# Four output buffers and written-out sends, and the second attention's vector steps in a new order

## What was changed

`YT` becomes four buffers, one for each job of a group, and the semaphores of the sends go by these four. GpSimd's sends are written out without the loop and without the one-element adds. Before the first sends, half of the last sequence is scattered with the first job and one tile more with each of the next four. `aim` waits for the earlier send of the same buffer. In the second attention VectorE's list is put into a new order with nine drains, and in ScalarE's list `copy_x2`, `root_heads` and `roots` move.

```diff
-        YT = [sb(f"YT{u}", [P, ROWS // P, D]) for u in range(2)]
+        YT = [sb(f"YT{m}", [P, ROWS // P, D]) for m in range(UNROLL)]
...
-            def send_all(n):
-                def send_group(i):
-                    if natural(n, i):
-                        return
+            def send_all(n, between=None):
+                for i in range(LEAD[n], LEAD[n] + JOBS[0] // UNROLL):
                     for m in range(UNROLL):
                         u = m % 2
-                        wait_apart(g, s(f"b{n}_ysb{u}"), use(i, m) + 1, settle=(m == 0))
+                        if between is not None:
+                            between(UNROLL * i + m)
+                        g.wait_ge(s(f"b{n}_ysb{u}"), use(i, m) + 1)
                         for a_ in range(ROWS // P):
                             g.indirect_dma_start(ys[n], bass.IndirectOffsetOnAxis(spot[m][:, a_:a_ + 1], 0),
-                                                 YT[u][:, a_, :], None, bounds_check=2 * TOKENS - 1,
-                                                 oob_is_err=False).then_inc(s(f"b{n}_st{u}"), 16)
-                every_group(g, n, send_group)
-            for i in range(SEQS):
+                                                 YT[m][:, a_, :], None, bounds_check=2 * TOKENS - 1,
+                                                 oob_is_err=False).then_inc(s(f"b{n}_st{m}"), 16)
+            for i in range(SEQS - 1):
                 scatter(i)
-            send_all(0)
+            def last_sequence(job):
+                half = T // 2
+                if job <= half:
+                    scatter(SEQS - 1, range(half) if job == 0 else [half + job - 1])
+            send_all(0, last_sequence)
...
                     stage(1, features)
-                    stage(4, root_heads)
                     stage(2, high)
                     stage(1, squares)
                     stage(0, copy_z)
                     stage(-4, copy_logits)
+                    stage(-3, copy_x2)
+                    stage(4, root_heads)
                     stage(2, copy_q)
-                    stage(-3, copy_x2)
+                    roots()
                     stage(6, copy_x1)
                     stage(5, copy_qkv)
                     stage(-8, copy_sums)
-                    roots()
...
+                    stage(-1, add_attention)
+                    stage(3, newton_heads(0))
+                    stage(8, add_expert(0))
+                    routes(stage, 0)
+                    v.drain()
+                    stage(3, newton_heads(1))
+                    stage(8, add_expert(1))
+                    stage(2, product0a)
+                    inverse()
+                    routes(stage, 1)
+                    v.drain()
                     stage(3, newton_heads(2))
-                    stage(2, sum_k)
+                    newton_both(0)
+                    stage(2, product0b)
+                    routes(stage, 2)
+                    v.drain()
+                    stage(3, scale_heads)
+                    newton_both(1)
+                    routes(stage, 3)
+                    v.drain()
+                    stage(3, turn)
+                    newton_both(2)
+                    routes(stage, 4)
+                    v.drain()
+                    stage(3, add_turned)
+                    stage(-2, normalise2)
+                    stage(7, normalise1)
+                    stage(2, products)
+                    v.drain()
                     stage(4, sum_squares)
-                    inverse()
-                    routes(stage, 0)
-                    stage(-1, add_attention)
-                    stage(8, add_expert(0))
+                    stage(8, stats1)
+                    stage(3, sum_k)
                     v.drain()
-                    stage(8, add_expert(1))
-                    newton_both(0)
-                    routes(stage, 1)
                     stage(-1, stats2)
-                    stage(2, product0a)
-                    stage(3, scale_heads)
+                    stage(8, moments1)
+                    stage(0, new_state)
                     v.drain()
-                    stage(8, stats1)
-                    newton_both(1)
-                    routes(stage, 2)
                     stage(-1, moments2)
-                    stage(2, product0b)
                     stage(4, inverse_heads)
-                    stage(3, turn)
-                    v.drain()
-                    stage(8, moments1)
-                    routes(stage, 3)
-                    newton_both(2)
-                    stage(3, add_turned)
-                    stage(4, newton_heads(0))
-                    v.drain()
-                    routes(stage, 4)
-                    stage(4, newton_heads(1))
-                    stage(0, new_state)
-                    stage(7, normalise1)
-                    stage(-2, normalise2)
-                    stage(2, products)
                     v.drain()
```

More of the change, by code:

```diff
@@ L184, in program @@
                 s(f"{name}{n}")
-            for name in ("xt cols h sig act y ysb st", "xt cols h act y ysb st")[n].split():
+            for name in ("xt cols h sig act y ysb", "xt cols h act y ysb")[n].split():
                 for u in range(2):
@@ L188, in program @@
             for m in range(UNROLL):
+                s(f"b{n}_st{m}")
+            for m in range(UNROLL):
                 for name in "x w spot".split():
                     s(f"b{n}_{name}{m}")
-        words = [sb(f"word{n}", [1, 128]) for n in range(2)]
-        spots = itertools.count(1)
         block_ = ctx.enter_context(nc.Block())
[L196 to L204, removed]
         LAST = (JOBS[0] // UNROLL - 1, JOBS[1] // UNROLL - 1)
@@ L520, in _ @@
                 load_group(i)
-            for u in range(2):
-                sp.wait_ge(s(f"b0_st{u}"), 32 * (JOBS[0] // 2))
+            for m in range(UNROLL):
+                sp.wait_ge(s(f"b0_st{m}"), 32 * (JOBS[0] // UNROLL))
             def body(i):
@@ L559, in load_got_pair @@
                 if p == 0:
-                    for u in range(2):
-                        sp.wait_ge(s(f"b1_st{u}"), 32 * (JOBS[0] // 2))
+                    for m in range(UNROLL):
+                        sp.wait_ge(s(f"b1_st{m}"), 32 * (JOBS[0] // UNROLL))
                 if p >= 8:
@@ L596, in _ @@
             g.memset(vpad[:, :, :, :].rearrange("p t g c -> p (t g c)"), 0.0)
-            g.memset(words[1][:, :], 0.0)
             g.memset(pads[:, :, :], 0.0)
@@ L602, in _, with scatter @@
             g.drain()
-            def scatter(i):
+            def scatter(i, own=range(T)):
                 g.wait_ge(s("a0_idx"), i + 1)
-                for t in range(T * (i % 2), T * (i % 2) + T):
+                for t in own:
+                    t += T * (i % 2)
                     for c in range(2):
@@ L840, in _ @@
             v.memset(ones3[:, :], 1.0)
-            v.memset(words[0][:, :], 0.0)
             v.memset(eps1[:, :], EPS)
@@ L1014, in finish @@
                     v.wait_ge(s(f"b{n}_y{u}"), k + 1)
-                    sent = min(k - 2 * LEAD[n], JOBS[0] // 2) if isinstance(k, int) else k - 2 * LEAD[n]
-                    wait_earlier(v, s(f"b{n}_st{u}"), 32 * sent)
+                    sent = min(i - LEAD[n], JOBS[0] // UNROLL) if isinstance(i, int) else i - LEAD[n]
+                    wait_earlier(v, s(f"b{n}_st{m}"), 32 * sent)
                     bt = BT[0] if n == 0 else BT[m]
-                    v.tensor_tensor(YT[u][:, :, :], banks[6 + u][:, 0:ROWS].rearrange("p (a d) -> p a d", d=D),
+                    v.tensor_tensor(YT[m][:, :, :], banks[6 + u][:, 0:ROWS].rearrange("p (a d) -> p a d", d=D),
                                     bt[:, :].unsqueeze(1).broadcast_to([P, ROWS // P, D]), ALU.add)\
@@ L1024, in finish @@
                         v.drain()
-                        v.tensor_tensor(rows, rows, YT[u][:, :, :], ALU.add)
+                        v.tensor_tensor(rows, rows, YT[m][:, :, :], ALU.add)
                 def aim(i, m):
@@ L1031, in aim @@
                     v.wait_ge(s(f"b{n}_w{m}"), 16 * (1 + n) * (i + 1))
+                    wait_earlier(v, s(f"b{n}_st{m}"), 32 * (i - LEAD[n]))
                     v.scalar_tensor_tensor(spot[m][:, :], XT[m][:, :, D + 1], WT[m][:, (FF + 4, 2 * FF + 4)[n]:(FF + 5, 2 * FF + 5)[n]],
```

## The computation

```python
x = x + L0_attn(layernorm(x))            # linear attention, 16 heads of 8
x = x + L0_ffn(layernorm(x))             # 8 gated experts, top 2 of each token
# second attention: per-head rmsnorm, rotary embedding, squared scores, causal
q, k = rope(rmsnorm(q, norm_w)), rope(rmsnorm(k, norm_w))
scores = einsum('bqhd,bkhd->bhqk', q, k)
pattern = square(scores / D_HEAD) * tril(ones(S, S))
x = x + einsum('bhqk,bkhd->bqhd', pattern, v).reshape(B, S, D_MODEL) @ Wo.T
x = x + L1_ffn(layernorm(x))             # shared expert + 8 experts, top 2 of each token
```

## Baseline

| | before |
|---|---|
| time, median of 3 runs | 1567.71 us (1564.3 to 1573.17) |
| profiled execution: time / span | 1575.97 us / 1574.2 us |
| busy: TensorE / VectorE / ScalarE / GpSimd | 1313.9 / 1026.1 / 721.1 / 702.9 us |
| chain that ended last, largest shares | VectorE 37%, issue 25%, GpSimd 15%, TensorE 9% |

### Its profile

How to read it: one execution, slowest core, us unless ns; L and a number is a source line. 1 busy time by engine, 2 the same in 40 slices (tenths; PEclk the granted TensorE clock), 3 DMA queues, 4 the chain that set the end, 5 groups by cost and what they waited for, 6 DMA issues and landing times.

```text
span 1574.2 us, 40873 instructions
## 1 busy us (share of the span) xinstructions
PE 1313.9 (83%) x13792; PEld 1045.8 (66%) x13792; DVE 1026.1 (65%) x3847; ACT 721.1 (46%) x2207; POOL 702.9 (45%) x760
## 2 busy tenths in 40 slices
PE   4887886659998848898888888888878999999997
PEld 1555554448887725565656655565667999889887
DVE  5888877434554459999999999999742222222268
ACT  1322231112222227777777777777633444444443
POOL 1034554755666532222445444444670555555500
PEclk9999897779999968999999999999988999999999
DMA  4000111345665520011111111111187777777776
GB/s 140 4 29 28 40 40 37 111 142 141 164 161 142 141 59 7 24 26 27 40 44 38 43 40 41 40 40 32 37 219 182 221 230 224 212 216 215 208 198 174
DMA packets 151529, 163.63 MB, mean 104 GB/s; under 512 B 20019, under 2 KB 122299, under 8 KB 151378
## 3 DMA queue, kind: packets, MB, share of 16 engines
q1 hardware_dynamic: 133970, 127.79, 30.1%
q0 software_dynamic: 17408, 33.87, 6.3%
HBM read 116.96 MB, written 46.70 MB: 104 GB/s over the span
## 4 chain that ended last, share of the span: by engine, by line
DVE 37%; issue 25%; POOL 15%; PE 9%; DVEq 7%; POOLq 4%; ACT 2%; DMA 1%; SPq 0%
POOL ys L620 11%; DVE turned L1188 7%; POOLq L201 3%; DVE X L1144 2%; DVE WT L1208 2%; POOL xs L608 2%; PE bank L1355 2%; PE bank L1361 2%; POOL word L204 2%; DVE scaled L1191 2%; DVEq L1278 1%; DVE qk L1180 1%; DVEq L1250 1%; POOL xs L643 1%; DVE bn L1149 1%
## 5 line engine op out<-in xcount | busy, mean ns | idle before, releaser
L1398 PE MATMUL bank<-XC,WT 128*128 128x256 f32 x1408 | 345.6, 389 | 27.1 <-DVE XC L1050 26.9
L620 POOL DMA_INDIRECT ys<-YT,spot x288 | 285.3, 990 | 93.3 <-issue 93.3
L1398 PEld LDWEIGHTS bank<-XC,WT 128*128 128x128 f32 x1408 | 259.5, 194 | 64.1 <-DVE XC L1050 34.7
L1018 DVE TENSOR_TENSOR YT<-bank,BT 128x256 f32<-128x256 f32 x176 | 74.5, 423 | 325.1 <-DMA ys<-YT,spot 214.6
L674 ACT ACTIVATE HT<-bank,WT 128x256 f32<-128x256 f32 x416 | 174.3, 470 | 239.6 <-PE bank L1398 237.1
L635 POOL TENSOR_SCALAR_AFFINE_SELECT score<-score 128x2048 f32<-128x2048 f32 x64 | 129.5, 2024 | 305.7 <-ACT score L759 305.7
L1409 PEld LDWEIGHTS bank<-WT,HT 128*128 128x128 f32 x1664 | 202.0, 192 | 5.3
L608 POOL DMA_INDIRECT xs<-xn,idx x128 | 123.1, 962 | 183.3 <-DVE idx L364 144.8
L1409 PE MATMUL bank<-WT,HT 128*128 128x128 f32 x1664 | 202.4, 275 | 0.0
L672 ACT ACTIVATE SG<-bank,WT 128x256 f32<-128x256 f32 x144 | 60.4, 471 | 214.7 <-PE bank L1398 214.7
L643 POOL DMA_INDIRECT xs<-xn,idx x128 | 132.3, 1034 | 43.8 <-issue 30.8
(11 more groups left out here) (233 smaller groups left out, 2496.7 us busy)
## 6 DMA issues: line engine op xcount, KB each, us to landing
WT<-w_exp SPq DMA_DIRECT2D x88, 514.5 KB, 3.7
XT<-xs SPq DMA_DIRECT2D x144, 130.0 KB, 2.7
WT<-w_exp SPq DMA_DIRECT2D x72, 258.5 KB, 2.8
got<-ys SPq DMA_DIRECT2D x64, 128.0 KB, 2.9
BT<-b_out SPq DMA_DIRECT2D x89, 64.0 KB, 4.1
ys<-YT,spot POOLq DMA_INDIRECT x288
X<-x_in SPq DMA_DIRECT2D x8, 512.0 KB, 4.2
xs<-xn,idx POOLq DMA_INDIRECT x256, 2.4
```

The costliest lines, as they stand in the source:

```text
L620: g.indirect_dma_start(ys[n], bass.IndirectOffsetOnAxis(spot[m][:, a_:a_ + 1], 0), YT[u][:, a_, :], None, bounds_check=2 * TOKENS - 1, oob ...
L1018: v.tensor_tensor(YT[u][:, :, :], banks[6 + u][:, 0:ROWS].rearrange("p (a d) -> p a d", d=D), bt[:, :].unsqueeze(1).broadcast_to([P, ROWS ...
L1398: last = pe.matmul(hp[:, c, :], WT[m][:, P * cc:P * (cc + 1)], XC[u], start=True, stop=True)
```

## Expected

The prediction took the vector engine to set the second attention's pace, busy 379.48 of 400 us. It summed 1568 - 50 (second attention) - 25 (first experts) - 5 (second experts) = 1488 us and predicted 1490, between 1435 and 1550.

## On the chip

Change in run time: -0.5%.

| | before | after |
|---|---|---|
| time, median of 20 runs each | 1573.38 us | 1565.12 us |
| ratio, with its 95% interval | | 0.995 (0.9932 to 0.9969) |
| first mask of the second attention starts | 598.5 us | 570.1 us |
| first to last of the 64 masks | 531.0 us | 555.4 us |
| last mask to the end of the span | 444.6 us | 437.7 us |

The kernel became 8 us faster, 0.5%. The last three lines are worked out from the start times of the masks in GpSimd's timeline and the two spans (1574.2 and 1563.2 us), one profiled execution of each kernel. Up to the first mask 28.4 us were gained, behind the last one 6.9 us; in between 24.4 us were lost. That adds up to the 11 us between the spans.

The account below looks back on a forecast made before the run.

Parts of the forecast that it names:

- from which 50 us were expected: Second attention: if all 89 us of held-up turning products come back, less some 40 us for drains, about 50 us net.
- I expect it to land mostly on that second part: Second attention: the causal mask, released by ScalarE's squares alone, falls mostly beside the reductions, statistics and reciprocals ending each step.
- 89 us for the vector products that the mask holds up: Second attention: 128 turning products average 904 ns against some 210 undisturbed, losing about 89 us beside the mask.
- Four more drains in each step at some 40 us: Second attention: nine drains a step instead of five, 0.15 us each with lost overlap, some 40 us over 72 steps.
- 25 us from the first experts' sends: First experts: four buffers, no loop, no dummy adds and earlier first sends bring TensorE near full, some 25 us gained.
- 5 us from the second's: Second experts: already near TensorE's limit, so only 5 us gained.
- The way named to the other side, 1585 us: Second attention: mask falls on first-part products, 89 us stay lost, drains add 40, sends give 25; slower had chance 0.12.

## Review

### Why the prediction was wrong

The forecast was 1490 us, 78 us less than before; 1565 came, 8 us less. The main cause: nothing bound GpSimd's causal mask to the second part of VectorE's steps in the second attention, the reductions and statistics that the new list puts at their end, and where the mask ran beside the first part it held VectorE up. One added wait, the mask behind the step's products, took the changed kernel from 1565 to 1498.75 us (0.995 to 0.9515 of the time before). The second attention, from which 50 us were expected, gave some 30 us back instead; the sends gained 40.

- **"I expect it to land mostly on that second part": this step failed.** The mask starts when ScalarE has squared the scores, and that moment drifts against VectorE's list: 7 of the 64 masks began beside the second part, 9 inside the products, 48 earlier. Of the 63 steps between them 26 stayed under 8.2 us, 26 took 8.2 to 10 us and 11 more than 10; with the wait 54 stayed under 8.2 us and none took more than 10. Where the mask began 0.03 us before a normalisation of 0.34 us, this took 2.05 us; where it began 0.16 us into one, the mask itself took 2.64 us instead of 2.00. With the wait, no addition of the turned halves (the last step of the rotary embedding) was longer than 427 ns; without it the longest took 2,105 ns.
- **What a hold-up sets off was not in the sum.** The sums of squares stood behind it late in VectorE's list, ScalarE's roots and copies behind them, TensorE behind those. In the longest step, 12.4 us, TensorE stood still for 3.36 us and afterwards ran at its 1.2 GHz level: eight products took 2.08 us instead of 1.16. In all 11 steps above 10 us the mask held VectorE up and TensorE's mean clock was 0.57 to 0.85 of full speed; in 49 of the 52 others it was 1.00. The 11 took 123.8 us together, 39 us more than 11 steps of the 7.73 us that the tied mask gave. That is over half of the 68 us by which the 63 steps were longer than with the wait (8.82 against 7.73 us on the mean). So fewer hold-ups cost as much: 62 masks of 64 held an instruction up with the old list and 35 with the new, and taking 15/16 of the mask away gave some 65 us in either.
- **89 us for the vector products that the mask holds up, all of it to come back: right in kind, too high.** With the old lists, taking away 15/16 of the mask gave about 65 us. The sum itself was somewhat high: it put an undisturbed turning product at some 210 ns, half of a pair's time, and with 15/16 of the mask gone one lasted 274 ns in the median, which makes it some 81 us. In the run without most of the mask TensorE was busy 392.18 of 400 us, so it left little more to be had; that it set the limit was not tried by itself.
- **Four more drains in each step at some 40 us: not measured alone.** The whole new order, without a mask to meet, cost about 30 us more than the old one. How much of that the drains are is open.
- **25 us from the first experts' sends and 5 us from the second's: too low.** With the sends changed alone the kernel took 1534.35 us, about 40 us less. The first mask came 36 us earlier (562.6 against 598.5 us); TensorE rose from 37.51 to 40.00 us of 40 in the first experts. Behind the last mask some 7 us were gained.
- **The way named to the other side, 1585 us, had the mechanism.** There the mask falls on the first part, its price stays, the drains come on top and the sends take 25 us off. Measured: the price stayed (65 us with the old lists, 67 with the new), the new lists added 30, the sends took 40 off. It should have had the larger chance, for the kernel had no wait that would hold the mask in its place.

### What to carry to other kernels

When two engines hold each other up, sorting one engine's list into a part that minds and a part that doesn't is only half of the change: the other engine's instruction must be bound to its part by a wait. Here the wait cost nothing that could be measured: 1498.75 us with it against 1500.18 us with the mask on one head of sixteen. Before the gain of freed time is booked, it is to be held against the busy time of the next engine in that stretch, and the engines behind the held-up instruction are to be followed to the one whose clock can fall. Counting hold-ups is not enough: here 35 of them cost as much as 62 had, and behind the worst of the 35 TensorE's clock fell.

### What the runs showed of the hardware that was not expected

The hold-up goes both ways: 2.05 us for a normalisation of 0.34 us begun 0.03 us after the mask, 2.64 us for a mask begun 0.16 us into a normalisation. Both count as busy. It does not go by the size of what is held: an operation on 128 x 2 elements took 1.97 us. Where the two start close together, the starts on record do not tell which one waits. This normalisation began 0.07 us before the mask and was held up all the same:

```profile
770.62 2.14 DVE L1282 TENSOR_SCALAR xn<-X,moments,recs 128x128 f32<-128x128 f32 x1
770.69 2.00 POOL L629 TENSOR_SCALAR_AFFINE_SELECT score<-score 128x2048 f32<-128x2048 f32 x1 [3.77 <-ACT score L753]
```

The Trainium skill, on its page "SBUF — State Buffer", section "Who interferes with whom", says that a vector instruction with two inputs in SBUF contends with a GpSimd instruction that reads SBUF, that scalings can contend in their two-port modes, that reductions never do on this chip, and that the order of issue decides who waits. The traces agree on what contends: a reduction (0.42 us) and a product with one input in PSUM (0.29 us) ran beside the mask at their usual length, additions of two SBUF tiles (2,105 ns instead of 426) and normalisations (2.05 us instead of 0.34) did not. On the order they leave it open: the records give starts, and no run shows the order of issue itself.
